# Four tiles instead of six made block by block beside the closing rounds of a graph-attention kernel

## The chip, the cores and the metric

The kernel runs on the 8 cores of one Trainium2 chip. Each core computes 1024 of the 8192 rows of the output; no core talks to another. The metric is the device time in microseconds of the slowest core.

## What is computed

```python
def gat(x, adj, W, b_W, a_vec, b_a):          # x 8192 x 128, adj 8192 x 8192 int32
    h = x @ W.T + b_W
    e = (h @ a1)[:, None] + (h @ a2)[None, :] + b_a[0]
    e = where(e > 0, e, 0.2 * e)
    scores = where(adj > 0, e, -9e15)
    return softmax(scores, axis=1) @ h
out = layernorm(x + gat(x, adj, ...), axis=-1)
```

## The kernel before

A core's 1024 rows are 8 **blocks** of 128. The 8192 columns are 64 **tiles** of 128, taken two at a time as 32 **pairs**. The exponential of a score is a product of a row factor and a column factor, on either side of the sign of the score, so the attention sums become matrix products of 0/1 masks with the scaled rows of x.

For every pair SyncE loads 1 MB of adjacency. ScalarE makes the signs (line 358) and, for some pairs, half of the edge bytes (line 376). VectorE makes the other edge bytes (line 732) and from both the two masks of the pair: `positive` (line 737) and `negative` (line 742), which sets `neg_done`. The scaled rows of x, split in a high and a low half, come four tiles at a time (`product`, `high_parts` line 371, `low_parts` line 717, which sets `lo_done`).

TensorE keeps one PSUM bank for each block. `tile_sums(t, b)` adds tile t to block b with three matmuls: one of 258 columns (line 535) and two of 129 (line 537). This is called a tile-block below; there are 64 x 8 of them. `tile_ready(t)` waits for the masks of the tile's pair and, for every fourth tile, for its parts.

The order on TensorE is in two pieces. Tiles 0 to 57 (`range(TILES - LAST)`) each go through blocks 0 to 7 in turn. Then TensorE waits for `wt_made` (the product of line 421 on ScalarE, issued when ScalarE is through its own work on the pairs), and takes block after block: for block b the tiles 58 to 63, then `acc_done`, then the matmuls of the closing rounds, `apply_w` of block b-3 (line 574) and `turn` of block b-2 (line 570).

A closing round b (b from 0 to 11) is spread over three engines, each of which works strictly in the order of its own list:

- ScalarE: `scale(b)` (line 433, waits for `acc_done`), `deviation(b-4)` (line 444), `turned_out(b-2)` (line 439), `norm(b-5)` (line 452).
- VectorE: `combine(b)` (line 861, waits for `scale(b)`), `add_up(b-3)` (line 882), `row_sums(b)` (line 868), `moments(b-3)` (line 887), `inverse_deviation(b-4)` (line 897), `gather(b-3)` (line 892), `shift(b-4)` (line 907), `inverse(b)` (line 873). In round 2 it also does `largest_square` and `range_flag` (lines 781 to 798). The last block is finished by `last_norm` (line 902). After it there is only the store of the last rows.
- TensorE: the two matmul steps named above. `turn(n)` needs `row_sums(n)`, `apply_w(n)` needs `turned_out(n)`.

The masks of the last pair are made before VectorE's `rest_of_rows` (line 748), which is its last work ahead of the closing rounds.

Of the kernel before, what the change touches and what calls it, by code (L numbers as in the profile page):

```python
# [38 lines left out]
MASK_RING = 7  # L39
PART_RING = 8  # L40
FIRST = 2
LAST = 6
AHEAD = 10
QUAD = 4
PROD_RING = 2
# [19 lines left out]
def gat_rows(nc, adj_t, x_groups, params, out):  # L65
# [10 lines left out]
    with ctx:  # L76
# [406 lines left out]
        def _(pe):  # L483
# [64 lines left out]
            def tile_ready(t):  # L548
                p = t // PAIR
                if t == 0:  # L550
                    pe.wait_ge(first_neg, 1)
                elif p == 0 or t % PAIR == 0:
                    pe.wait_ge(neg_done, p + 1)
                if p < QUAD // PAIR:
                    pe.wait_ge(first_lo, p + 1)
                elif t % QUAD == 0:
                    pe.wait_ge(lo_done, t // QUAD)

            for t in range(TILES - LAST):
                tile_ready(t)  # L560
# [18 lines left out]
            for b in range(BLOCKS):  # L579
                for t in range(TILES - LAST, TILES):  # L580
                    if b == 0:
# [480 lines left out]
```

## Time and profile before

| | us |
|---|---|
| runs shown | 155.08, 154.78, 155.16 (median 155.08) |
| the profiled execution | 155.85 |
| its span on the slowest core (core 5) | 154.1 |
| spans of the other seven cores | 152.6 to 153.4 |
| TensorE, VectorE, ScalarE busy on core 5 | 136.5 (89%), 136.8 (89%), 129.8 (84%) |

The chain of work that ended last is, from 131.74 us on, TensorE's tile-blocks up to the last block, then ScalarE's scale of that block, then VectorE's closing work to the end. The profile is of one execution; a row gives the start and the duration of an instruction on one core, both in us from the start of the span, and start to start is the better measure of what an instruction costs its queue, as instructions of one engine overlap at their ends.

### The profile page before, as it was taken

The numbers are of one execution on the slowest core, as the hardware profiler recorded it, in microseconds if no ns is written. First come the engines' busy times: TensorE is split into PE (matmuls) and PEld (weight loads), VectorE is DVE, ScalarE is ACT, GpSimd is POOL, SyncE is SP. The second block draws the span as 40 slices with busy tenths as digits, with TensorE's granted clock in tenths as the row PEclk, the third lists the DMA queues.
The fourth block names the chain that finished last, engine by engine and source line by source line (L and its number), as shares of the span: only waits on it lengthen the run. The fifth ranks groups of instructions, "written<-read, shape, count | busy, mean of one in ns | idle before, by whom it ended". The sixth has DMA issues, their size and how long they took to land.

```text
span 154.1 us, 4200 instructions; the slowest of 8 cores (152.6 to 154.1 us)
## 1 busy us (share of the span) xinstructions
PE 136.5 (89%) x1621; PEld 122.8 (80%) x1621; DVE 136.8 (89%) x356; ACT 129.8 (84%) x178; POOL 11.2 (7%) x26
## 2 busy tenths in 40 slices
PE   6898896979999599999999999999999998999620
PEld 1696785978888589899999999999999997899410
DVE  4359999999999999999996999999999999777880
ACT  3259998998987999999997999998999999536650
POOL 2000100202020000500400030030000000000000
PEclk9999999999999999999999999999999999999995
DMA  5799999999999999999999999999999400000111
GB/s 90 128 314 347 318 295 348 324 326 311 330 320 338 347 323 314 314 338 345 285 322 349 342 321 330 347 340 334 311 332 346 172 17 0 4 0 17 36 55 47
DMA packets 7512, 38.82 MB, mean 252 GB/s; under 512 B 832, under 2 KB 2112, under 8 KB 3520
## 3 DMA queue, kind: packets, MB, share of 16 engines
q1 hardware_dynamic: 7488, 38.51, 76.8%
q8 instruction: 14, 0.23, 0.7%
q14 instruction: 10, 0.08, 0.2%
HBM read 37.98 MB, written 0.52 MB: 250 GB/s over the span
## 4 chain that ended last, share of the span: by engine, by line
DVE 31%; DMA 18%; PE 8%; issue 7%; ACT 5%; DVEq 1%; ACTq 0%; SPq 0%
DMA adj_ring<-adj_t 18%; DVE edge L732 8%; DVE masks L737 6%; DVE parts L717 5%; DVE prod L682 4%; PE psum L537 3%; DVE masks L742 3%; PE psum L535 3%; ACT sign L358 3%; DVE scrap L656 2%; ACT edge L376 1%; DVE y L882 1%; PE psum L574 1%; DVE stats L887 1%; PE psum L570 0%
## 5 line engine op out<-in xcount | busy, mean ns | idle before, releaser
L535 PE MATMUL psum<-parts,masks 128*128 128x258 f16 x512 | 118.3, 273 | 7.3 <-DVE masks L742 4.2
L537 PE MATMUL psum<-parts,masks 128*128 128x129 f16 x1024 | 118.4, 221 | 0.0
L537 PEld LDWEIGHTS psum<-parts,masks 128*128 128x128 fp8e4 x1024 | 99.8, 97 | 6.7
L358 ACT ACTIVATE sign<-s_row,s_neg 128x1024 int8<-128x1024 f32 x63 | 68.4, 1136 | 0.0
L535 PEld LDWEIGHTS psum<-parts,masks 128*128 128x128 fp8e4 x512 | 50.3, 98 | 10.2 <-DVE masks L742 5.0
L732 DVE TENSOR_SCALAR edge<-adj_ring 128x1024 uint8<-128x1024 int32 (+1 forms) x31 | 27.6, 890 | 1.2 <-DMA adj_ring<-adj_t 1.2
L737 DVE SCALAR_TENSOR_TENSOR masks<-edge,sign 128x512 uint32<-128x512 uint32 (+1 forms) x33 | 22.3, 675 | 1.2 <-ACT edge L376 0.4
L376 ACT ACTIVATE edge<-adj_ring,half 128x1024 int8<-128x1024 int32 x19 | 21.6, 1135 | 0.9 <-DMA adj_ring<-adj_t 0.9
L742 DVE SCALAR_TENSOR_TENSOR masks<-edge,masks 128x512 uint32<-128x512 uint32 (+1 forms) x33 | 22.0, 667 | 0.3
L682 DVE TENSOR_TENSOR prod<-x_all,vk 128x1032 f32<-128x1032 f32 (+1 forms) x17 | 19.7, 1161 | 0.1
L717 DVE TENSOR_TENSOR parts<-prod,parts 128x1032 f16<-128x1032 f32 x15 | 18.4, 1224 | 0.0
L371 ACT CAST parts<-prod 128x1032 f16<-128x1032 f32 x15 | 15.8, 1054 | 1.5 <-DVE prod L682 1.5
L656 DVE SCALAR_TENSOR_TENSOR scrap<-x_all,w_row 128x128 f32<-128x128 f32 x60 | 14.3, 284 | 0.0
L328 POOL TENSOR_SCALAR vk<-v,tops 128x16 f32<-128x16 f32 (+1 forms) x8 | 5.7, 708 | 84.4 <-ACT v L350 84.4
L433 ACT ACTIVATE scaled<-psum,u 128x258 f32<-128x258 f32 x8 | 3.8, 476 | 6.2 <-PE psum L537 6.2
L391 ACT ACTIVATE scaled<-x_all 128x1032 f16<-128x1032 f32 x8 | 8.4, 1053 | 0.0
L487 PE MATMUL psum<-busy 128*128 128x512 f16 x15 | 5.9, 516 | 1.4 <-POOL busy L314 1.4
L574 PE MATMUL psum<-wt,num_t 128*128 128x128 f32 x16 | 3.7, 310 | 2.1 <-ACT num_t L439 2.1
L326 POOL COPY x_all<-tops 128x8 f32<-128x8 f32 (+1 forms) x8 | 4.8, 604 | 7.9 <-DVE tops L669 7.9
L861 DVE SCALAR_TENSOR_TENSOR high<-psum,u,scaled 128x129 f32<-128x129 f32 x8 | 2.8, 353 | 2.7 <-ACT scaled L433 2.7
L656 DVE DVE_READ_ACCUMULATOR scrap<-x_all,w_row 128x1 f32 x60 | 4.8, 80 | 0.0
L574 PEld LDWEIGHTS psum<-wt,num_t 128*128 128x128 f32 x16 | 2.4, 190 | 2.7 <-ACT num_t L439 2.7
(95 smaller groups left out, 72.8 us busy)
## 6 DMA issues: line engine op xcount, KB each, us to landing
adj_ring<-adj_t SPq DMA_DIRECT2D x31, 1024.0 KB, 25.9
x_all<-x_groups SPq DMA_DIRECT2D x7, 516.0 KB, 26.9
adj_ring<-adj_t SPq DMA_DIRECT2D x2, 512.0 KB, 8.9
x_all<-x_groups SPq DMA_DIRECT2D x2, 258.0 KB, 4.8
out<-o SPq DMA_DIRECT2D x8, 64.0 KB, 1.6
par<-params SPq DMA_DIRECT2D x1, 128.0 KB, 24.7
par<-params SPq DMA_DIRECT2D x1, 66.0 KB, 2.9
```

The lines of the kernel that those rows point to most:

```text
L358: nc.scalar.activation(sign[:, p % SIGN_RING, k * R:(k + 1) * R], s1_row[:], ACT.Sign, bias=s2_neg[:, t:t + 1], scale=-1.0).then_inc(sign_ ...
L371: nc.scalar.copy(quad_parts(q, 0), prod[:, q % PROD_RING, :, :, :]).then_inc(hi_done, 1)
L376: nc.scalar.activation(edge8[:, p % SIGN_RING, R:PAIR * R], adj_ring[:, p % ADJ_RING, R:PAIR * R], ACT.Sign, bias=half[:], scale=-1.0).the ...
L391: nc.scalar.activation(square[:], x_all[:, g * GROUP:(g + 1) * GROUP, :].rearrange("p t d -> p (t d)"), ACT.Square, accum_out=x_sq[:, g:g ...
L535: nc.tensor.matmul(acc_pos(b), mask(0), part(0, 0, PARTS), start=(t == 0), stop=(t == TILES - 1), skip_group_check=True)
L537: last = nc.tensor.matmul(acc_neg(b), mask(1), part(1, lo, lo + DA), start=False, stop=(t == TILES - 1 and lo > 0), skip_group_check=True)
L656: nc.vector.scalar_tensor_tensor(scrap[:, t % SCRAPS, :], x_all[:, t, 0:D], -1.0, w2_row[:], ALU.mult, ALU.mult, accum_out=s2_neg[:, t:t + ...
L682: return nc.vector.tensor_tensor(out, x_all[:, lo:hi, :].rearrange("p t (a d) -> p t a d", a=1).to_broadcast([P, hi - lo, 2, DA]), vk[:, : ...
L717: nc.vector.tensor_tensor(quad_parts(q, DA), prod[:, q % PROD_RING, :, :, :], quad_parts(q, 0), ALU.subtract).then_inc(lo_done, 1)
L732: nc.vector.tensor_scalar(edge[:, p % SIGN_RING, cols], adj_ring[:, p % ADJ_RING, cols], 0.0, float(EDGE), ALU.is_gt, ALU.mult).then_inc(e ...
L737: return nc.vector.scalar_tensor_tensor(masks[:, p % MASK_RING, 0, words], edge32[:, p % SIGN_RING, words], EDGE * WORD, sign32[:, p % SIG ...
L742: return nc.vector.scalar_tensor_tensor(masks[:, p % MASK_RING, 1, words], edge32[:, p % SIGN_RING, words], EDGE * WORD, masks[:, p % MASK ...
```

## The change

One constant is changed. Tiles 58 and 59 move from the block-by-block piece to the piece in which a tile goes through all blocks in order; the closing piece is left with tiles 60 to 63. Nothing is added or removed: the same matmuls add into the same banks. The last `pair_done` is now that of tiles 58 and 59, and `wt_made` is waited for after them.

```diff
 PART_RING = 8
 FIRST = 2
-LAST = 6
+LAST = 4
 AHEAD = 10
```

The two loops that read it:

```python
for t in range(TILES - LAST):
    tile_ready(t)
    for b in range(BLOCKS): ...
...
for b in range(BLOCKS):
    for t in range(TILES - LAST, TILES): ...
```

## Rows read from the trace of the kernel before

**Rows 1.** Cores view: span of a core, and its mean granted TensorE clock
```profile
core 0: 153.4 us, clock 0.976
...
core 4: 153.2 us, clock 0.981
core 5: 154.1 us, clock 0.987
```

**Rows 2.** Timeline, TensorE, core 5: start us, us, engine, line, op, tiles, idle before
```profile
129.64 0.28 PE L537 MATMUL psum<-parts,masks 128*128 128x129 f16 x2
130.47 0.28 PE L535 MATMUL psum<-parts,masks 128*128 128x258 f16 x1 [0.55 <-ACT wt L421]
...
131.28 0.28 PE L537 MATMUL psum<-parts,masks 128*128 128x129 f16 x2
131.74 0.28 PE L535 MATMUL psum<-parts,masks 128*128 128x258 f16 x1 [0.17 <-DVE masks L742]
...
141.76 0.44 PE L574 MATMUL psum<-wt,num_t 128*128 128x128 f32 x2
...
142.15 0.27 PE L535 MATMUL psum<-parts,masks 128*128 128x258 f16 x1
...
143.53 0.44 PE L574 MATMUL psum<-wt,num_t 128*128 128x128 f32 x2
```

**Rows 3.** Timeline, VectorE, core 5: masks of pairs 29 and 31, closing rounds, last instruction
```profile
125.81 0.69 DVE L742 SCALAR_TENSOR_TENSOR masks<-edge,masks 128x512 uint32<-128x512 uint32 x1
...
130.99 0.69 DVE L742 SCALAR_TENSOR_TENSOR masks<-edge,masks 128x512 uint32<-128x512 uint32 x1
...
135.76 0.35 DVE L861 SCALAR_TENSOR_TENSOR high<-psum,u,scaled 128x129 f32<-128x129 f32 x1 [0.50 <-ACT scaled L433]
...
137.48 0.35 DVE L861 SCALAR_TENSOR_TENSOR high<-psum,u,scaled 128x129 f32<-128x129 f32 x1
...
138.63 0.13 DVE L873 RECIPROCAL rden<-num 128x1 f32<-128x1 f32 x1
...
142.55 0.35 DVE L861 SCALAR_TENSOR_TENSOR high<-psum,u,scaled 128x129 f32<-128x129 f32 x1 [0.42 <-ACT scaled L433]
...
143.60 0.19 DVE L892 BATCH_NORM_AGGREGATE mv<-stats 128x2 f32<-128x6 f32 x1
...
143.74 0.16 DVE L873 RECIPROCAL rden<-num 128x1 f32<-128x1 f32 x1
144.32 0.35 DVE L861 SCALAR_TENSOR_TENSOR high<-psum,u,scaled 128x129 f32<-128x129 f32 x1 [0.42 <-ACT scaled L433]
...
149.75 0.34 DVE L902 TENSOR_SCALAR o<-y,mv 128x128 f32<-128x128 f32 x1
```

**Rows 4.** Timeline, ScalarE, core 5: closing rounds
```profile
132.41 0.48 ACT L433 ACTIVATE scaled<-psum,u 128x258 f32<-128x258 f32 x1 [0.30 <-PE psum L537]
...
142.34 0.28 ACT L444 ACTIVATE mv<-mv,eps 128x1 f32<-128x1 f32 x1
142.52 0.26 ACT L439 COPY num_t<-psum 128x128 f32<-128x128 f32 x1
142.67 0.50 ACT L452 ACTIVATE o<-y,mv 128x128 f32<-128x128 f32 x1
143.73 0.48 ACT L433 ACTIVATE scaled<-psum,u 128x258 f32<-128x258 f32 x1 [0.56 <-PE psum L537]
```

**Rows 5.** Timeline, TensorE, core 0: end of tile 61 on block 0, tile 62
```profile
130.06 0.28 PE L537 MATMUL psum<-parts,masks 128*128 128x129 f16 x2
130.24 0.28 PE L535 MATMUL psum<-parts,masks 128*128 128x258 f16 x1
```

**Rows 6.** Timeline, ScalarE, core 0: scale of block 0
```profile
130.91 0.48 ACT L433 ACTIVATE scaled<-psum,u 128x258 f32<-128x258 f32 x1 [0.31 <-PE psum L537]
```

**Rows 7.** Timeline, VectorE, core 0: combine of block 7, last instruction
```profile
142.82 0.35 DVE L861 SCALAR_TENSOR_TENSOR high<-psum,u,scaled 128x129 f32<-128x129 f32 x1 [0.42 <-ACT scaled L433]
...
148.49 0.34 DVE L902 TENSOR_SCALAR o<-y,mv 128x128 f32<-128x128 f32 x1
```

## The prediction

> **What bounds the kernel now.** I read the cores view first. Core 5 ends last with a span of 154.1 us; core 0 has 153.4 us and core 4 153.2 us [rows 1]. The profiled execution took 155.85 us, which is its longest span and 1.75 us around it. The median of the runs shown is 155.08 us; less 1.75 that is a span of 153.3 us, the span of cores like 0 and 4 and not that of core 5. So two kinds of core have to be followed: one like core 5, late in this execution, and one like core 0, which by that sum is what the shown runs end with.
>
> Then the timeline of TensorE around the border of its two pieces. Pairs of the 129-column matmuls stand 0.23 us apart for one tile-block (half of that lies between a row of line 537 and the next of line 535). On core 5 the last matmuls of tile 57 start at 129.64, so tile 58 could start at 129.76. It starts at 130.47, waiting for `wt_made`: 0.71 us idle. Tiles 58 to 61 of block 0 follow, and tile 62 could start at 131.28 + 0.12 = 131.40 but starts at 131.74: 0.34 us idle [rows 2]. The reader should see why: the masks of pair 31 start at 130.99 and take 0.69 us, to 131.68 [rows 3], 0.06 us ahead of tile 62. Core 5 thus has 1.05 us of idle TensorE. Core 0 has almost none: its tile 62 could start at 130.06 + 0.12 = 130.18 and starts at 130.24 [rows 5]. There TensorE arrives just as the masks do.
>
> Then the closing rounds. From block to block TensorE needs six tile-blocks, 142.15 to 143.53 = 1.38 us, and from 141.76 to 142.15, 0.39 us, for `apply_w` and `turn`: 1.77 us a round [rows 2]. VectorE's round runs from 142.55 (combine) to 143.74 (its last step, which takes 0.16), and the next combine is at 144.32, after 0.42 us of waiting for ScalarE's scale [rows 3]. So in the kernel before TensorE paces the rounds, and VectorE has less than half a microsecond to spare in each. After the combine of block 7 VectorE is never long idle: from 144.32 to the last instruction at 149.75, 5.43 us, is its own work [rows 3].
>
> **The change part by part.** I write T for the time at which TensorE can start tile 58, 129.76 on core 5.
>
> *The moved tile-blocks.* The 14 tile-blocks of tiles 58 and 59 for blocks 1 to 7 now come ahead of block 0's end. They cost the same 0.23 us. Their masks are long there: those of pair 29 are made from 125.81 [rows 3], and their parts came with tile 56. Nothing is queued behind a new wait, as there is none; no DMA moves, and SyncE's and GpSimd's lists are past their work on the pairs. The wait for `wt_made` is passed at T + 16 x 0.23 = T + 3.68, on core 5 133.44, long after ScalarE's product (which released TensorE by 130.47) and after the masks of pair 31 at 131.68. So both idle stretches go: 1.05 us on core 5, 0.06 us on core 0.
>
> *Block 0 is finished later.* Now T + 20 x 0.23 = T + 4.60. Scale of block 0 started 0.21 us after the last tile-block's slot: 131.74 + 2 x 0.23 = 132.20 against 132.41 [rows 2, 4]. New: T + 4.81, on core 5 134.57 instead of 132.41. On core 0, T is 130.18 - 4 x 0.23 = 129.26, so scale starts at 134.07 instead of 130.91 [rows 5, 6]. All of VectorE's and ScalarE's closing work starts two to three microseconds later, and the time between, in which VectorE has nothing to do, is lost for it.
>
> *The rounds have a new pacer.* TensorE's round is now 4 x 0.23 + 0.39 = 1.31 us. VectorE's round takes 143.74 - 142.55 = 1.19 us up to the start of its last step, and that step costs between 0.10 (an estimate: steps of this size in the round start that close, two of them between 143.60 and 143.74 with 0.07 each) and its full 0.16: 1.29 to 1.35 us [rows 3]. Alone, that is equal to TensorE's. But VectorE does not start the full rounds on time. From combine 2 to combine 3 it has 137.48 - 135.76 = 1.72 us of work, because `range_flag` sits in round 2 [rows 3]; before, that met a TensorE step of about 1.5 us and was nearly covered, now it meets one of about 1.03 (4 x 0.23 and a `turn`). VectorE falls 0.7 us behind and cannot catch up, as its rounds are not shorter than TensorE's.
>
> *The sum for VectorE,* from scale 0: 0.59 to its combine (143.73 to 144.32 for block 7) [rows 3, 4]; 2 x 0.92 to combine 2, paced by TensorE; 1.72 to combine 3; round 3 is 138.63 - 137.48 = 1.15 and 0.10 to 0.16, so 1.25 to 1.31; then three rounds of 1.29 to 1.35. Sum 0.59 + 1.84 + 1.72 + 1.25 + 3 x 1.29 = 9.27, or with the upper values 9.51. I take 9.32, near the lower end, since steps of this engine overlap at their ends in all these rows.
>
> *Does a ring of waits make it longer?* ScalarE's list: the aggregation of line 892 starts 1.05 us into VectorE's round and lasts 0.19; then come deviation, the copy 0.18 later, the norm another 0.15 later, which lasts 0.50, and only then the scale of the block two rounds on, 0.59 ahead of its combine [rows 3, 4]. That is 1.05 + 0.19 + 0.18 + 0.15 + 0.50 + 0.59 = 2.66 us in two rounds, and some hundredths for each hand-over: 1.33 to 1.38 a round. It is as long as VectorE's round, so it is a second reason why rounds don't become shorter than 1.3, and it bounds the sum from above at about 9.6.
>
> *Result for a core.* Combine of block 7 on core 5: 134.57 + 9.32 = 143.89 against 144.32 [rows 3]: 0.43 us earlier. On core 0: 134.07 + 9.32 = 143.39 against 142.82 [rows 7]: **0.57 us later**. The work behind it is VectorE's and stays: 5.43 us on core 5, 148.49 - 142.82 = 5.67 us on core 0 [rows 3, 7]. So the profiled execution would end at 153.4 + 0.57 = 153.97 on core 0 and 154.1 - 0.43 = 153.67 on core 5, that is 153.97 + 1.75 = 155.7 us against its own 155.85. The runs shown end with a core of the other kind: 155.08 + 0.57 = 155.65. A core gains only where TensorE's idle time was above 0.06 + 0.57 = 0.63 us; executions in which a core of middling lateness ends last take a little off. I predict **155.6 us**.
>
> **The rivals.** *Rival 1, TensorE stays the pacer* (no measurable change). If the small work in round 2 finds a gap, or VectorE's rounds run at 1.2 us, scale of block 7 comes at scale 0 + 7 x 0.92 + 4 x 0.39 + 0.11 = 8.11 (the 0.11 is the lone `turn`, what is left of 132.41 to 143.73 after 7 x 1.38 and 4 x 0.39 [rows 4]), combine 7 at 8.70. That is 0.62 less than my 9.32: core 0 stays within 0.05 us of before, and the time is about 155.0 us. For it: VectorE had 0.42 us of waiting in each full round [rows 3]. Against it: the 0.46 us that two tile-blocks take off a round is more than that. The Trainium skill, Perfetto Trace Analysis, Optimization Strategies, tells one to keep the matmul engine as highly used as possible and to clear what it idles for; this change does that, and by that rule it would be no loss anywhere. Core 0 has nothing to clear but 0.06 us, core 5 has 1.05. Chance 0.22.
>
> *Rival 2, the late core sets the time* (faster). If the executions that are timed end with a core like core 5, with more than 0.63 us of idle TensorE, they gain 0.43 us: 155.08 - 0.43 = 154.65. For it: the profile itself is such an execution. Against it: its 155.85 is 0.7 above the highest run shown. Chance 0.13.
>
> *Rival 3, the rounds grow beyond their own work* (slower than forecast). If each hand-over in the ring over ScalarE, or `apply_w` waiting for a late `turned_out`, adds up to 1.45 us a round, four rounds add 4 x 0.15 = 0.6 us: 156.2. It decides once the late copy holds TensorE back by more than the 0.7 us that VectorE is behind it. For it: in the new order `turned_out` stands behind a deviation that waits for VectorE's aggregation. Against it: three rounds lie between. Chance 0.15.
>
> That the change does not do what it says can be left out: both loops read the one constant.
>
> **How the numbers follow.** Forecast 0.50, rivals 0.22, 0.13 and 0.15. About 0.3% (0.47 us) is what a measurement of this kernel can tell from no change. The forecast's own range is 155.4 to 155.9: the upper value of the sum adds 0.2, middling late cores take 0.2 off. About 0.35 of its 0.50 lies over 155.55. Slower: 0.35 + 0.15 = 0.50. Within: 0.15 + 0.22 = 0.37. Faster: 0.13. The range takes in rival 1 and most of rival 3 and leaves out rival 2: 154.9 to 156.1.
>
> **What would show it.** In the profile of the changed kernel: TensorE's idle before lines 535 for `wt` and masks gone on every core; scale of block 0 on core 0's kind about 3.2 us later, with VectorE waiting for it; combines 3 to 7 about 1.3 us apart with no wait for ScalarE's scale ahead of most of them (rival 1: combines 1.31 apart with a wait ahead of each, and combine 3 not late; rival 3: distances of 1.4 and more); TensorE waiting for `turned_out` between blocks 5 and 7; the spans of the cores closer together. TensorE's clock is another unknown: on core 0 and core 5 the work behind combine 7 differs by 0.24 us, and a core may change from one to the other. I am wrong if the slowest core in ordinary executions is not of core 0's kind, or if VectorE's work in round 2 shrinks when it is not waiting.

## The result, and the profile after

| | before | changed |
|---|---|---|
| median of 9 runs, us | 155.08 | 155.82 |
| lowest and highest | 154.38, 155.67 | 155.48, 156.43 |
| ratio, 95% interval | | 1.0045 (1.0028 to 1.0061) |
| profiled execution, us | 155.85 | 155.83 |
| its longest span | 154.1 (core 5) | 154.0 (cores 0 and 1) |

The change makes the kernel slower by 0.45%, 0.7 us. Measured again in a later set (below) it was 1.0026 (1.0011 to 1.0041). The two profiled executions take the same time; the one of before was of a late core, as [rows 1] had it, and only the runs tell the two kernels apart.

The cores view of the changed kernel:

```profile
core 0: 154.0 us, clock 0.980
core 1: 154.0 us, clock 0.980
...
core 4: 152.1 us, clock 0.977
```

Core 1 is read here, as a core of core 0's kind. VectorE, timeline (the rows that answer to [rows 3]): the masks of pair 31, the combines of block 0 and of blocks 2 to 7, the last instruction.

```profile
129.84 0.69 DVE L742 SCALAR_TENSOR_TENSOR masks<-edge,masks 128x512 uint32<-128x512 uint32 x1
...
135.01 0.35 DVE L861 SCALAR_TENSOR_TENSOR high<-psum,u,scaled 128x129 f32<-128x129 f32 x1 [3.34 <-ACT scaled L433]
...
136.84 0.35 DVE L861 SCALAR_TENSOR_TENSOR high<-psum,u,scaled 128x129 f32<-128x129 f32 x1
...
138.56 0.35 DVE L861 SCALAR_TENSOR_TENSOR high<-psum,u,scaled 128x129 f32<-128x129 f32 x1
...
139.75 0.33 DVE L861 SCALAR_TENSOR_TENSOR high<-psum,u,scaled 128x129 f32<-128x129 f32 x1
...
140.99 0.34 DVE L861 SCALAR_TENSOR_TENSOR high<-psum,u,scaled 128x129 f32<-128x129 f32 x1
...
142.47 0.35 DVE L861 SCALAR_TENSOR_TENSOR high<-psum,u,scaled 128x129 f32<-128x129 f32 x1
...
143.77 0.35 DVE L861 SCALAR_TENSOR_TENSOR high<-psum,u,scaled 128x129 f32<-128x129 f32 x1
...
149.21 0.35 DVE L902 TENSOR_SCALAR o<-y,mv 128x128 f32<-128x128 f32 x1
```

Note the 3.34 us of waiting ahead of combine 0: scale 0 now comes 3.88 us after the masks of pair 31 are done, where it came 0.73 us after them [rows 3, 4]. From combine 2 to 3 there are 1.72 us again, the same as before, and no later combine shows a long wait for a scale. The other steps are 1.19, 1.24, 1.48 and 1.30 us.

ScalarE, timeline (against [rows 4]): scale of block 0, then deviation and copy of round 4, the scale of block 5, and the scales of blocks 6 and 7.

```profile
134.41 0.48 ACT L433 ACTIVATE scaled<-psum,u 128x258 f32<-128x258 f32 x1 [3.45 <-PE psum L537]
...
139.82 0.30 ACT L444 ACTIVATE mv<-mv,eps 128x1 f32<-128x1 f32 x1 [0.75 <-DVE mv L892]
140.02 0.25 ACT L439 COPY num_t<-psum 128x128 f32<-128x128 f32 x1
140.17 0.48 ACT L433 ACTIVATE scaled<-psum,u 128x258 f32<-128x258 f32 x1
...
141.88 0.48 ACT L433 ACTIVATE scaled<-psum,u 128x258 f32<-128x258 f32 x1
...
143.18 0.48 ACT L433 ACTIVATE scaled<-psum,u 128x258 f32<-128x258 f32 x1
```

TensorE, timeline (against [rows 2]): the end of block 5 and what follows, and the last matmuls of block 7.

```profile
139.58 0.28 PE L537 MATMUL psum<-parts,masks 128*128 128x129 f16 x2
140.32 0.49 PE L574 MATMUL psum<-wt,num_t 128*128 128x128 f32 x2 [0.47 <-ACT num_t L439]
140.65 0.27 PE L570 MATMUL psum<-ident,num 128*128 128x128 f32 x1
...
142.86 0.28 PE L537 MATMUL psum<-parts,masks 128*128 128x129 f16 x2
```

TensorE has finished block 5 at 139.70 and stands for 0.6 us (0.47 of it put down to the copy) ahead of `apply_w(2)`. The copy (140.02) stood on ScalarE's list behind the deviation (139.82), and that waited for VectorE's aggregation. That one stand makes the 1.48 us step: scale 6 comes at 141.88. Behind it the order is set by TensorE again: block 7 is done at 142.98, scale 7 starts 0.20 us later, and combines 6 and 7 each start 0.59 us after their scale, the distance at which combines followed their scale in the kernel before. There is no wait for `wt_made` or for masks on any core, as the change intended.

On every core of this execution it is 9.35 to 9.37 us from scale 0 to combine 7; in the kernel before it was 11.90 to 11.92. Scale 0 stands at T + 4.81 now and stood at T + 1.65 on a core without idle TensorE (T as in the prediction). So combine 7 stands at T + 14.17 in place of T + 13.56: 0.61 us later.

### The profile page after: what moved, and what is told of

It reads as the page before. It is cut to its first block, busy times and chain, and to the rows that moved or that the text cites. A ratio compares the mean times of both kernels' runs of the same rounds, so it can differ in the third digit from the quotient of the medians.

```text
span 154.0 us, 4200 instructions; the slowest of 8 cores (152.1 to 154.0 us)
## 1 busy us (share of the span) xinstructions
PE 137.1 (89%) x1621; PEld 123.5 (80%) x1621; DVE 136.4 (89%) x356; ACT 130.1 (84%) x178; POOL 12.4 (8%) x26
## 4 chain that ended last, share of the span: by engine, by line
PE 50%; DVE 15%; issue 3%; ACT 1%; DVEq 0%
PE psum L537 25%; PE psum L535 24%; DVE prod L682 2%; DVE edge L732 2%; DVE masks L742 2%; DVE parts L717 2%; DVE masks L737 1%; DVE y L882 1%; DVE scrap L656 1%; DVE stats L887 1%; PE psum L574 1%; DVE mv L892 1%; DVE num L868 0%; ACT scaled L433 0%; DVE mv L897 0%
## 5 line engine op out<-in xcount | busy, mean ns | idle before, releaser
L328 POOL TENSOR_SCALAR vk<-v,tops 128x16 f32<-128x16 f32 (+1 forms) x8 | 7.3, 917 | 82.6 <-ACT v L350 82.6
```

## The experiments

All ratios are to the kernel before, run on the same chip within the same set. The last column is the median over the runs of the median of the eight cores' spans; in the kernel before it was 152.65 to 152.7 us in each of the three sets. Of the kernel before it scatters less from execution to execution than the slowest core does (a standard deviation of 0.2 us against 0.3 to 0.4). It has no interval on record: 0.5 us in it is clear of that scatter, 0.1 us is not.

| kernel | ratio, 95% interval | scale 0 to combine 7 | combine 7 less T | median core |
|---|---|---|---|---|
| before (6 tiles) | 1 | 11.91 | 13.56 | 152.65 to 152.7 |
| 4 tiles, again | 1.0026 (1.0011 to 1.0041) | 9.36 | 14.17 | 153.18 |
| 4, range work early | 0.9981 (0.9959 to 1.0003) | 8.69 | 13.50 | 152.55 |
| 6, range work early | 0.9998 (0.9972 to 1.0024) | 11.91 | 13.56 | 152.7 |
| 5 tiles | 0.9963 (0.9947 to 0.9980) | 10.28 | 13.48 | 152.6 |
| 2 tiles | 1.0201 (1.0164 to 1.0239) | 8.95 | 16.98 | 155.88 |
| 4, copy first | 0.9994 (0.9975 to 1.0013) | 9.08 | 13.89 | 152.82 |
| 6, masks late | 1.0054 (1.0033 to 1.0076) | 11.91 | 14.74 | 153.75 |
| 4, masks late | 1.0036 (1.0016 to 1.0055) | 9.36 | 14.17 | 153.17 |
| 5, masks late | 0.9978 (0.9953 to 1.0003) | 10.28 | 13.48 | 152.55 |
| 4, range early and copy first | 1.0003 (0.9988 to 1.0018) | 8.69 | 13.50 | 152.5 |
| 5 tiles, again | 0.9995 (0.9975 to 1.0015) | 10.28 | 13.48 | 152.6 |

"Combine 7 less T" is worked out: 1.65, 4.81, 3.20 or 8.03 us to scale 0 for six, four, five or two tiles, and the column before it; for six tiles with late masks it is 143.80 less 129.06 on core 2.

**The range work of round 2.** Edit, with four tiles and with six:

```diff
+            largest_square()
+            range_flag()
             for b in range(BLOCKS + 4):
                 if b < BLOCKS:
                     combine(b)
...
-                if b == 2:
-                    largest_square()
-                    range_flag()
```

> Four closing tiles, and VectorE's range work (lines 781 to 798) moved from round 2 to ahead of combine 0, where VectorE now waits over 3 us. Theory (VectorE enters the full rounds 0.7 us late because of that work and cannot catch up): combine 3 comes when scale 3 is there, about 3.5 us after combine 0... TensorE paces rounds at 1.31 us, scale 0 to combine 7 is 8.7 us instead of 9.36, and the time goes back to within 0.15 us of the kernel before (155.0 to 155.2 where that has 155.08). Rival (the loss is in VectorE's and ScalarE's full rounds themselves, or in the late start as such): still 0.4 to 0.6 us slower than before.

Measured: 0.9981, and on all eight cores 8.68 or 8.69 us from scale 0 to combine 7. VectorE on core 2, the first and last of the range work and the combines:

```profile
131.69 0.15 DVE L781 TENSOR_REDUCE range_part<-x_sq 128x1 f32<-128x8 f32 x1
...
132.54 0.16 DVE L798 SCALAR_TENSOR_TENSOR flags<-ranges 128x1 f32<-128x1 f32 x1
135.09 0.35 DVE L861 SCALAR_TENSOR_TENSOR high<-psum,u,scaled 128x129 f32<-128x129 f32 x1 [2.38 <-ACT scaled L433]
...
136.92 0.35 DVE L861 SCALAR_TENSOR_TENSOR high<-psum,u,scaled 128x129 f32<-128x129 f32 x1
...
137.96 0.35 DVE L861 SCALAR_TENSOR_TENSOR high<-psum,u,scaled 128x129 f32<-128x129 f32 x1 [0.16 <-ACT scaled L433]
...
139.25 0.35 DVE L861 SCALAR_TENSOR_TENSOR high<-psum,u,scaled 128x129 f32<-128x129 f32 x1
...
140.57 0.35 DVE L861 SCALAR_TENSOR_TENSOR high<-psum,u,scaled 128x129 f32<-128x129 f32 x1
...
141.88 0.35 DVE L861 SCALAR_TENSOR_TENSOR high<-psum,u,scaled 128x129 f32<-128x129 f32 x1
...
143.18 0.35 DVE L861 SCALAR_TENSOR_TENSOR high<-psum,u,scaled 128x129 f32<-128x129 f32 x1
```

The work now lies in the long wait, combine 3 follows combine 2 by 1.04 us and waits for its scale, and the later steps are 1.29 to 1.32 us, which is TensorE's round. TensorE's stand ahead of `apply_w(2)` is gone as well, as the aggregation that it hung on comes earlier. This took 0.67 us out of 9.36, all that the four-tile kernel had lost and 0.06 more. The theory held for the rounds; the time came out 0.3 us under that of the kernel before (medians 154.98 and 155.32), a little lower than the 0.15 us that was allowed, and its interval just reaches no change. Four tiles without the edit were not measured in this set.

> Six closing tiles, the range work moved alone. Theory: combine 0 comes about 0.9 us later, but rounds 0 to 2 of VectorE are shorter (0.9 us) than TensorE's (1.38 us), so it has caught up by combine 3 and TensorE paces the rest: within 0.1 us of before, combine 7 at the same distance from scale 0 (11.9 us). Rival (the range work is on the path in the kernel before too): 0.2 us faster.

Measured: 0.9998 and 11.91 us. With six tiles the same edit buys nothing: the work was hidden there. So the range work is a cost only together with the change. The interval of this ratio would not exclude the 0.2 us of the rival; the unchanged 11.91 us does.

**More and fewer closing tiles.** Edits: `LAST = 5` and `LAST = 2`.

> Five closing tiles: only tile 58 moves. TensorE's round is 5 x 0.23 + 0.39 = 1.54 us, above VectorE's 1.24. Theory: VectorE is 0.5 us late at combine 3 and has caught up by combine 5; scale 0 at T + 3.2, combine 7 at T + 13.5, before T + 13.56: no change on a core that had no idle TensorE, up to 1 us less on a core whose masks were late. Median 0 to 0.3 us faster than before. Rival (each moved tile costs its share, half of the change): 0.3 us slower.

> The five-tile kernel once more, on the same chip as the other two: 0.3 to 0.6 us under before, level with four tiles and both edits, 0.8 to 1.1 us under four tiles alone. Rival (its first measurement was luck of one chip): within 0.1 us of before.

Measured: 0.9963 (medians 154.81 and 155.32, more than the 0 to 0.3 us expected) on the first chip, 0.9995 on the second. VectorE on core 1 of the first, combines 2 to 7:

```profile
135.82 0.35 DVE L861 SCALAR_TENSOR_TENSOR high<-psum,u,scaled 128x129 f32<-128x129 f32 x1 [0.27 <-ACT scaled L433]
...
137.54 0.35 DVE L861 SCALAR_TENSOR_TENSOR high<-psum,u,scaled 128x129 f32<-128x129 f32 x1
...
138.74 0.34 DVE L861 SCALAR_TENSOR_TENSOR high<-psum,u,scaled 128x129 f32<-128x129 f32 x1
...
140.15 0.35 DVE L861 SCALAR_TENSOR_TENSOR high<-psum,u,scaled 128x129 f32<-128x129 f32 x1
...
141.69 0.35 DVE L861 SCALAR_TENSOR_TENSOR high<-psum,u,scaled 128x129 f32<-128x129 f32 x1 [0.19 <-ACT scaled L433]
...
143.22 0.35 DVE L861 SCALAR_TENSOR_TENSOR high<-psum,u,scaled 128x129 f32<-128x129 f32 x1 [0.19 <-ACT scaled L433]
```

VectorE is late at combine 3 (1.72 us again), makes up in one round of 1.20, and is released by ScalarE's scale again from combine 5 on: its steps are then 1.41, 1.54 and 1.53 us where its own work would take 1.24. TensorE paces the end, and combine 7 stands 0.08 us earlier than before. The median core is 0.1 us faster on both chips, which is within its scatter. That the slowest core can gain more than that where its masks are late is argued, not shown. The second set came out as the rival of its expectation had it, level with before: that five tiles beat six is shown for one chip and not for the other. That they beat four is shown on the second chip (medians 155.07 and 155.55 in one set), by 0.5 us and not by the 0.8 to 1.1 expected.

> Two closing tiles: TensorE's round would be 0.85 us, well under VectorE's. Theory (VectorE's closing work, some 9.3 us from scale 0 to combine 7, now starts at T + 8.0): combine 7 at T + 17.3, 3.8 us later than before, time about 158.8. Rival (TensorE's total work sets the end, as in the kernel before): no change.

Measured: 1.0201, median 158.59; the expectation was 158.8. VectorE's first full rounds are 1.19 and 1.24 us as with four tiles, although TensorE's would be 0.85. Its distance from scale 0 to combine 7 is 8.94 to 8.97 us on seven cores (9.36 on one, which stays unexplained). Halving the closing tiles once more starts VectorE 3.22 us later and gives back only 0.41. On the seven cores the last two steps are 1.32 to 1.33 and 1.26 to 1.27 us. There the list of ScalarE is the limit, in the order aggregation, deviation, copy, norm, scale: on core 2 it is 2.56 us from combine 4 to combine 6 and 2.58 from 5 to 7. The copy, the norm and scale 6 there, with combine 6 at 143.68:

```profile
142.57 0.24 ACT L439 COPY num_t<-psum 128x128 f32<-128x128 f32 x1
142.71 0.49 ACT L452 ACTIVATE o<-y,mv 128x128 f32<-128x128 f32 x1
143.11 0.46 ACT L433 ACTIVATE scaled<-psum,u 128x258 f32<-128x258 f32 x1
```

**ScalarE's order.** Edit, with four tiles:

```diff
+                for n in closing(b, 2):
+                    turned_out(n, n)
                 for n in closing(b, 4):
                     deviation(n)
-                for n in closing(b, 2):
-                    turned_out(n, n)
```

> Four closing tiles, and in every closing round ScalarE does turned_out ahead of deviation. In the changed kernel TensorE waited 0.47 us at 140.3 us for a copy that stood behind a deviation, and one step of VectorE's combines is 1.48 us in place of 1.24. Theory (this ring over three engines is the smaller part of the loss, the late start of VectorE's round 3 the larger): the wait goes, the long step falls to 1.24 to 1.33, scale 0 to combine 7 is 9.05 to 9.2 us in place of 9.36, and the time stays 0.2 to 0.5 us above before. Rival (the ring is the whole loss): back to the time of before. Rival (VectorE alone sets the rounds): no change from the four-tile kernel, 9.36.

Measured: 0.9994, and 9.07 or 9.08 us. VectorE on core 7, combines 3 to 7:

```profile
138.62 0.35 DVE L861 SCALAR_TENSOR_TENSOR high<-psum,u,scaled 128x129 f32<-128x129 f32 x1
...
139.81 0.33 DVE L861 SCALAR_TENSOR_TENSOR high<-psum,u,scaled 128x129 f32<-128x129 f32 x1
...
141.06 0.34 DVE L861 SCALAR_TENSOR_TENSOR high<-psum,u,scaled 128x129 f32<-128x129 f32 x1
...
142.31 0.33 DVE L861 SCALAR_TENSOR_TENSOR high<-psum,u,scaled 128x129 f32<-128x129 f32 x1
...
143.55 0.33 DVE L861 SCALAR_TENSOR_TENSOR high<-psum,u,scaled 128x129 f32<-128x129 f32 x1
```

The step of 1.48 us is gone, and VectorE runs 1.24 or 1.25 us a round without a wait: this is its own speed. Taking that wait away was worth 0.28 us of the 9.36; the 0.38 us that are left over the 8.70 of a TensorE that never waits are VectorE's lag from round 2. The time missed the expectation: level with before, where 0.2 to 0.5 us above was forecast. The section on the hardware has a part of that.

> Four closing tiles with both edits: the range work ahead of combine 0 and turned_out ahead of deviation. Theory: with the range work out of round 2 TensorE paces the rounds already, so the second edit changes nothing in them (scale 0 to combine 7 stays 8.69 us); but apply_w of block 7 comes 0.7 us sooner after the last tile-block and is 0.49 us long on every core, so the work behind combine 7 is 5.41 us on all cores in place of 5.43 or 5.67. Time 0.3 to 0.6 us under before. Rival (the two gains add: 0.67 and 0.28): 8.4 us from scale 0 to combine 7, 0.6 to 0.9 us under before.

Measured: 1.0003, 8.68 or 8.69 us on all cores. The two gains do not add, as expected. Its slowest core did not come out faster than that of before, against 0.3 to 0.6 us forecast, and why stays open; its median core was 0.2 us faster.

> The changed kernel once more, beside the other two of this call on one chip. A core without idle TensorE should be 4.81 + 9.36 - 13.56 = 0.6 us slower; ordinary slowest cores seem to have some 0.2 to 0.3 us of idle TensorE to give back (that is what the six-tile kernel with late masks and the five-tile kernel would need), which makes 0.3 to 0.7 us over before. If it is much nearer to zero, the first measurement was high.

Measured: 1.0026, the median core 0.5 us slower than before. By the medians (155.55 and 155.08) the slowest core lost 0.5 us, within the 0.3 to 0.7 expected and less than the 0.7 us of the first measurement.

**Late masks.** Two steps on VectorE ahead of the masks of pair 30, writing a tile that nobody reads:

```diff
                 whole = slice(0, WORDS)
+                if p == PAIRS - 2:
+                    for k in range(2):
+                        nc.vector.tensor_scalar(spare[:, k, :], s1_row[:], 0.0, None, ALU.add)
```

> The kernel before with two extra steps on VectorE ahead of the masks of pair 30 (1.2 us in all, into a tile that nobody reads), so that every core is like the late core of the first profile. Theory: TensorE, which had about 0.06 us of waiting on most cores, now waits 1.2 us more for the masks of pairs 30 and 31: 1.1 to 1.2 us slower than before, about 156.4.

> The same 1.2 us ahead of the masks of pair 30, with four closing tiles. Masks of pair 31 are then done at T + 2.1 us, and TensorE asks for them at T + 4.1. Theory: nothing of the delay is seen, the time is that of the four-tile kernel, 0.5 to 0.7 us above before, and 0.5 to 0.7 us under the six-tile kernel with the same delay: with late masks the sign of the change turns. Rival (VectorE's work as such sets the end): 1.2 us slower than the four-tile kernel.

> The same 1.2 us ahead of the masks of pair 30, with five closing tiles. TensorE asks for the masks of pair 31 at T + 8 x 0.23 + 3 x 0.23 = T + 2.5 us, they are done at T + 2.1. Theory: the delay is not seen either, the time is that of the five-tile kernel, 0 to 0.6 us below the kernel before. Rival (part of the gain of five tiles is VectorE's, not TensorE's wait): up to 1.2 us slower than that.

TensorE and VectorE with six tiles and late masks, core 2 (this copy has one more line ahead of these, so 535, 537 and 742 read 536, 538 and 743): the end of tile 61 and the start of tile 62; the added steps and the masks of pair 31.

```profile
129.86 0.28 PE L538 MATMUL psum<-parts,masks 128*128 128x129 f16 x2
131.22 0.28 PE L536 MATMUL psum<-parts,masks 128*128 128x258 f16 x1 [1.07 <-DVE masks L743]
```

```profile
125.83 1.29 DVE L833 TENSOR_SCALAR spare<-s_row 128x1024 int8<-128x1024 f32 x2
...
130.46 0.69 DVE L743 SCALAR_TENSOR_TENSOR masks<-edge,masks 128x512 uint32<-128x512 uint32 x1
```

TensorE stands 1.24 us (129.98 to 131.22), and combine 7 moves 1.18 us. The median core is 1.1 us slower than before, as expected; the slowest core only 0.54%, 0.84 us, so the slowest cores of ordinary executions of the six-tile kernel seem to have some idle TensorE of their own: an estimate of 0.3 us, 1.18 less 0.84, which the interval of the ratio leaves anywhere between 0 and 0.7. In the profile of before three of eight cores had such time: core 5 with 1.05 us, core 3 with 0.75 and core 4 with 0.5; the others had at most 0.07. Core 3:

```profile
129.04 0.28 PE L535 MATMUL psum<-parts,masks 128*128 128x258 f16 x1 [0.25 <-ACT wt L421]
...
130.31 0.28 PE L535 MATMUL psum<-parts,masks 128*128 128x258 f16 x1 [0.17 <-DVE masks L742]
```

With four and five tiles the delay is not seen: median cores 153.17 and 152.55 us against 153.18 and 152.6 without it. With late masks four tiles are no slower than six (1.0036 against 1.0054, the intervals overlap; median cores 0.6 us faster), and five are 0.8% faster (0.9978 against 1.0054, intervals apart). That the sign of the change turns with late masks, as the expectation had it, is shown by the median cores and not by the ratios.

## Why the prediction was right, and where it was not

The forecast was 155.6 us and slower; it was 155.82, with 1.0045 and 1.0026 in two sets, around the 1.0034 that 155.6 would be.

- *Both idle stretches go.* Right: no wait for masks or `wt_made` is left on any core, and an added delay of 1.2 us on the masks, worth 1.1 us with six tiles, is worth nothing with four.
- *Scale of block 0 at T + 4.81.* Right. On core 1 masks of pair 31 end at 130.53 and scale 0 starts 3.88 us later; before, 0.73 us later on every core.
- *VectorE falls behind in round 2 by 0.7 us.* Right, and it is what the loss hangs on: moving that work away takes 0.67 us off and the whole loss with it. Part of that lag reached combine 7 by another way than forecast, as the next points say.
- *Three rounds of 1.29 to 1.35 us, as long as TensorE's.* Wrong in its parts, right in its sum by luck. VectorE's own round is 1.24 us (its last step gives way after 0.07 us, not 0.10 to 0.16), the first round 1.19 and not 1.25, and VectorE would catch up slowly. By these rounds alone the sum is 9.07, as measured with the copy first. It reached 9.36, near the 9.32 forecast, because one step was 1.48, from a stand of TensorE: two errors of about 0.25 us that cancel.
- *The ring over ScalarE is 1.33 to 1.38 us a round.* A real ring, 0.05 to 0.1 us too long. The norm gives way to the scale after 0.40 us (142.71 to 143.11 with two tiles) and not after its full 0.50, so the two-tile kernel ran it in 2.56 to 2.58 us for two rounds, 1.28 to 1.29 a round. With four tiles it did not show. What bound one round there was another ring, which the prediction had in rival 3: aggregation, deviation, copy, `apply_w`. The prediction had three rounds between them; VectorE's lag had used them up, and the place (between blocks 5 and 7) was as foreseen. It cost 0.28 us, once, not in each round.
- *Rival 1, TensorE paces.* Not as written: by it combine 7 comes 8.70 us after scale 0, and it came after 9.36. But the forecast, that VectorE alone paces to the end, is not right either. Combines 6 and 7 were released by their scales (0.59 us), which start 0.20 us after TensorE's last tile-block, so from its stand of 0.62 us on TensorE paced again. The stand itself hangs on VectorE's late round 3, and without it VectorE's own rounds would end only 0.28 us sooner. TensorE alone paces with five tiles, or with four and the range work early. (The 0.11 us of that rival's sum is 0.10 by its own rows.)
- *Rival 2, the late core sets the time.* Not in most runs, but part of it is there: the slowest core lost less than the 0.61 us of a core without idle time in the second set, 0.26% or 0.4 us. In the first set it lost 0.7. How much of the difference between the sets is chance is left open. The prediction read two kinds of core; cores 3 and 4 of the same profile stood between them, and core 3, with 0.75 us of idle TensorE, was one that would gain by its rule of 0.63.
- *The work behind combine 7 stays.* Right within 0.02 us for a given TensorE clock; the clock itself was the unknown named.
- *The spans of the cores come closer together.* Not so: 152.1 to 154.0 us in the profile of the changed kernel, 152.6 to 154.1 before.

## What to carry to other kernels

When work is shifted between a bulk piece and a piece that is shared with a second engine, compare the rounds of both engines after the shift, and look for one-off work in the early rounds: hidden under a long round of the pacing engine, it is in full view once that round is short and nothing later is short enough to catch up. The closing engine's idle time ahead of its first round is where such work belongs. Of the four splits measured here, with the same total work on TensorE, the one that left its round somewhat longer than VectorE's (five tiles, 1.54 us against 1.24) was never slower than the kernel before, and it absorbed the late masks too.

## What the hardware showed besides

The work behind combine 7 is 5.40 to 5.44 us on some cores and up to 5.69 on others, with no order by core number, in every kernel but the two with the copy first. It goes with the last `apply_w`. TensorE, line 574, first on core 1 and then on core 2 of the changed kernel:

```profile
145.54 0.49 PE L574 MATMUL psum<-wt,num_t 128*128 128x128 f32 x2 [0.71 <-ACT num_t L439]
...
146.98 0.49 PE L574 MATMUL psum<-wt,num_t 128*128 128x128 f32 x2 [0.72 <-ACT num_t L439]
```

```profile
144.94 0.49 PE L574 MATMUL psum<-wt,num_t 128*128 128x128 f32 x2 [0.70 <-ACT num_t L439]
...
146.39 0.80 PE L574 MATMUL psum<-wt,num_t 128*128 128x128 f32 x2 [0.73 <-ACT num_t L439]
```

Core 2 in three stretches: length, busy time of TensorE, its weight loads, VectorE, ScalarE and GpSimd with the instruction counts in brackets, granted clock, DMA share and GB/s:

```profile
138.00:142.00 4.00, 3.54 (x40) 3.19 (x40) 3.82 (x24) 2.86 (x11) 0.00 (x0) 1.00 0.01 2
142.00:146.00 4.00, 2.25 (x19) 1.66 (x16) 3.85 (x24) 2.76 (x10) 0.00 (x0) 0.97 0.17 49
146.00:150.00 4.00, 0.80 (x2) 0.50 (x2) 2.47 (x14) 2.08 (x7) 0.00 (x0) 0.50 0.21 60
```

On core 2 TensorE ran 3.54 us of the first four, 2.25 of the next and 0.80 of the last, and was granted 1.00, 0.97 and 0.50 of its clock, the lower of its two levels in the last; core 1 kept the full clock for longer (0.73 in the last stretch). The Trainium skill, TensorE: Matmul & The Clock Gate, section What's actually happening, has the same two levels, 2.4 GHz when busy and 1.2 when idle. The trace agrees: the low level comes on core 2 in the stretch in which TensorE ran 0.80 of 4 us. The last `apply_w` takes 0.49 us at the upper level and 0.80 at the lower, and `add_up(7)` and all behind it moves by 0.24 us. In the profile of before 3 cores had this (0.80, 0.80 and 0.72 us), in that of the changed kernel 5 of 8, in the two kernels with the copy first none of 16: there the last `apply_w` comes 3.1 to 3.4 us after the last tile-block in place of 4.1. That is probably a part of why copy first came out better than its rounds alone say; how large a part the runs do not tell.
